# A fused attention and mixture-of-experts layer: who fetches the tiles of expert rows, how many result buffers there are, and where the last batch's parts stand

### Which function is being tuned?

```python
def attn(x, Wkqv, bkqv, Wp, bp):                     # x: 4 x 512 x 128, 16 heads
    y = einsum('bnd,hde->bhne', x, Wkqv) + bkqv[None, :, None, :]
    k, q, v = y[..., :128], y[..., 128:256], y[..., 256:]       # v has 8 columns
    A = softmax(where(tril, q @ k.T / sqrt(128), -inf))
    return (A @ v).reshape(B, N, 128) @ Wp + bp

def ffn(xf, ...):                                    # 2048 tokens, 8 experts, 2 chosen
    probs = softmax(_ln(xf, router_ln_scale, router_ln_bias) @ router_w.T + router_b)
    topw, topi = top_k(probs, 2); topw = topw / sum(topw)
    gates = zeros((T, E)).at[arange(T)[:, None], topi].set(topw)
    def expert(ls, lb, W1, B1, W2, B2):              # hidden width 512
        return gelu(_ln(xf, ls, lb) @ W1.T + B1) @ W2.T + B2
    return einsum('te,etd->td', gates, vmap(expert)(...))

x = layernorm(x + attn(x, ...))
x = layernorm(x + ffn(x, ...))
```

### What does the change do?

The fetch of a tile leaves GpSimd's program. SyncE reads the tile's first slot number into a register and starts a plain DMA of 128 consecutive rows. The result buffers y_s, and their semaphores, are eight, not four. The last batch's parts stand at other places of the tile loop; its eight sends of rows follow one another after the scatter of tile 4; in the tile loop TensorE transposes tile k + 3 after layer two, and VectorE makes that tile's low part after the hidden bias. Part of the last batch's norm moves from GpSimd to VectorE.

```diff
@@ -27,7 +27,7 @@
 V_ALL_AT = 2 * TB * N + 2 * (JT + 1) * P + 4 * JT + 4 * JT + 3 * N // 2 + N + 8 * JT + H + NT * H + 2 * VC
 SLOTS = 128 * 152
 ZW = D + 2
-NZ = 16
+NZ, NY = 16, 8
 EPS_LN, EPS_MOE = 1e-5, 1e-6
 MASKED = -1e30
 P_SCALE = float(np.log(64.0))
@@ -68,7 +68,6 @@
 X_AT = {b - 1: b for b in range(1, B)}
 V_AT = {3: 2, 5: 3, 6: 4, 7: 5, 8: 6, 9: 7}
 PREP_AT = {4 + 2 * e: e for e in range(E)}
-FETCH_AT = {51 + t: t for t in range(LEVELS[0])}
 TABLE_AT = {43: ("count", 0), 44: ("experts", 0), 45: ("slots", 0), 59: ("count", 1), 60: ("experts", 1), 61: ("slots", 1)}
 
 
@@ -335,13 +334,11 @@
 
 
 
-        TILE_PE = {(0, "T"): ["P"], (1, "L1"): ["N"], (1, "T"): ["A"], (2, "L1"): ["C"], (4, "L1"): ["G"], (4, "T"): ["J"], (6, "T"): ["Q"]}
-        TILE_ACT = {(1, "gelu"): ["A"], (4, "hi"): ["G"], (5, "gelu"): ["Y"], (7, "hi"): ["H"]}
-        TILE_DVE = {(0, "y"): ["E"], (1, "lo"): ["N"], (2, "h"): ["C", "S"], (3, "y"): ["Z"], (4, "y"): ["R1", "R2"], (5, "h"): ["R3", "R4"],
-                    (6, "y"): ["R5"], (7, "h"): ["R6"], (7, "y"): ["count"], (8, "h"): ["experts"], (8, "y"): ["slots"]}
-        TILE_POOL = {0: ["V"], 5: [0, 1, 2, 3], 6: [4, 5, 6], 7: [7], 10: ["F"]}
-        EARLY_FETCH = range(LEVELS[0], LEVELS[1] - 2)
-        TILE_FETCH = {t: [LEVELS[1] - 2 + t] for t in range(2)} | {t: [t + 9] for t in range(LEVELS[1] - 9, NK - 9)}
+        TILE_PE = {(0, "T"): ["P"], (1, "L1"): ["N"], (1, "L2"): ["A"], (1, "T"): ["C"], (3, "T"): ["G"], (4, "L1"): ["J"], (5, "T"): ["Q"]}
+        TILE_ACT = {(1, "first"): ["A"], (3, "gelu"): ["G"], (4, "first"): ["Y"], (5, "gelu"): ["H"]}
+        TILE_DVE = {(0, "y"): ["E"], (1, "first"): ["N"], (2, "first"): ["C", "S"], (2, "y"): ["Z"], (4, "h"): ["R1", "R2"], (5, "first"): ["R3", "R4"],
+                    (5, "h"): ["R5"], (6, "h"): ["R6"], (7, "h"): ["count"], (8, "h"): ["experts"], (9, "h"): ["slots"]}
+        TILE_POOL = {0: ["V"], 4: list(range(2 * JT)), 10: ["F"]}
         X1_AT = 14
         FIRST_OF_LEVEL = {0: 0, LEVELS[0]: 1, LEVELS[1]: 2}
         LATE = B - 1
@@ -375,6 +372,19 @@
                 wait(sp, s_lbs, e)
                 sp.dma_start(w1_rows[:], w1[e].rearrange("(c h) d -> h c d", c=HC)).then_inc(s_w1r_in, 16)
 
+            def fetch_tile(k):
+
+                if k in FIRST_OF_LEVEL:
+                    level = FIRST_OF_LEVEL[k]
+                    sp.wait_ge(s_tab, level + 1)
+                    for b in ((0, 1), (2,), (3,))[level]:
+                        for i in range(2):
+                            sp.wait_ge(s_sent[b][i], 16 * JT)
+                if k >= NZ:
+                    sp.wait_ge(s_yout[(k - NZ) % NY], 16 * ((k - NZ) // NY) + 16)
+                first = sp.value_load(tile_slots[0:1, k:k + 1], min_val=0, max_val=SLOTS - P)
+                sp.dma_start(z_in[:, k % NZ, :], slots[bass.ds(first, P), :]).then_inc(s_zin[k % NZ], 16)
+
             sp.wait_ge(s_clear, 1)
             for e in range(E):
                 load_weights(e)
@@ -394,9 +404,14 @@
                 sp.wait_ge(s_t, G - 12 + 4 * q)
                 e = HEAD_AT[4 * q] // 2
                 sp.dma_start(b1_b[:, e:e + 2, :], b1_dram[e:e + 2].unsqueeze(0).to_broadcast([P, 2, HID])).then_inc(s_b1_in, 16)
-
-            for i in range(4):
-                sp.wait_ge(s_yout[i], 16 * len(range(i, NK, 4)))
+                if q == 0:
+                    for k in range(LEVELS[0]):
+                        fetch_tile(k)
+
+            for k in range(LEVELS[0], NK):
+                fetch_tile(k)
+            for i in range(NY):
+                sp.wait_ge(s_yout[i], 16 * len(range(i, NK, NY)))
             for b in (0, 2):
                 sp.dma_start(*load_y(b)).then_inc(s_yin[b], 16)
             for b in range(B):
@@ -489,8 +504,15 @@
                 link(pool.tensor_tensor(rstd_z[:, b, :], var_eps[:, b, :], neg_half[:], ALU.pow))
                 pool.tensor_tensor(offset_z[:, b, :], neg_mean[:, b, :], rstd_z[:, b, :], ALU.mult).then_inc(s_rstd_z[b], 1)
 
+            def late_rstd():
+
+                pool.wait_ge(s_mv[LATE], 1)
+                pool.tensor_tensor(rstd_z[:, LATE, :], var_eps[:, LATE, :], neg_half[:], ALU.pow).then_inc(s_rstd_z[LATE], 1)
+
             def first_rstd(b):
                 pool.wait_ge(s_rstd_z[b], 1)
+                if b == LATE:
+                    pool.tensor_scalar(neg_mean[:, b, :], mv[:, b, :, 0], -1.0, None, ALU.mult)
                 link(pool.tensor_scalar(var_eps[:, b, :], mv[:, b, :, 1], 1.0, EPS_LN, ALU.mult, ALU.add))
                 link(pool.tensor_tensor(rstd[:, b, :], var_eps[:, b, :], neg_half[:], ALU.pow))
                 pool.tensor_tensor(offset[:, b, :], neg_mean[:, b, :], rstd[:, b, :], ALU.mult).then_inc(s_sums, 1)
@@ -513,24 +535,10 @@
                 pool.indirect_dma_start(slots, bass.IndirectOffsetOnAxis(slot_i[:, b * JT + j, i:i + 1], 0),
                                         z[i][:, j, :], None).then_inc(s_sent[b][i], 16)
 
-            def fetch_tile(k):
-
-                if k in FIRST_OF_LEVEL:
-                    level = FIRST_OF_LEVEL[k]
-                    pool.wait_ge(s_b1w, 16)
-                    pool.wait_ge(s_tab, level + 1)
-                    for b in ((0, 1), (2,), (3,))[level]:
-                        for i in range(2):
-                            pool.wait_ge(s_sent[b][i], 16 * JT)
-                if k >= NZ:
-                    pool.wait_ge(s_yout[(k - NZ) % 4], 16 * ((k - NZ) // 4) + 16)
-                pool.indirect_dma_start(z_in[:, k % NZ, :], None, slots,
-                                        bass.IndirectOffsetOnAxis(tile_slots[:, k:k + 1], 0)).then_inc(s_zin[k % NZ], 16)
-
             def send_y(k):
 
                 pool.wait_ge(s_ys, k + 1)
-                pool.indirect_dma_start(y_dram, bass.IndirectOffsetOnAxis(z_in[:, k % NZ, D:D + 1].bitcast(i32), 0), y_s[:, k % 4, :], None).then_inc(s_yout[k % 4], 16)
+                pool.indirect_dma_start(y_dram, bass.IndirectOffsetOnAxis(z_in[:, k % NZ, D:D + 1].bitcast(i32), 0), y_s[:, k % NY, :], None).then_inc(s_yout[k % NY], 16)
 
             def add_projection_bias(b):
                 if b == 0:
@@ -559,8 +567,6 @@
                 if k in SENDS:
                     for n in SENDS[k][1]:
                         send_rows(SENDS[k][0], n)
-                if k in FETCH_AT:
-                    fetch_tile(FETCH_AT[k])
                 if k in X_AT or k == B - 1:
                     add_projection_bias(k)
                 if k in PREP_AT:
@@ -569,19 +575,15 @@
                     bias_product(PREP_AT[k])
             mask_probabilities(G - 1)
 
-            for t in EARLY_FETCH:
-                fetch_tile(t)
             for k in range(NK):
                 send_y(k)
                 for name in TILE_POOL.get(k, []):
                     if name == "V":
-                        both_rstd(LATE)
+                        late_rstd()
                     elif name == "F":
                         first_rstd(LATE)
                     else:
                         send_rows(LATE, name)
-                for t in TILE_FETCH.get(k, []):
-                    fetch_tile(t)
             for b in range(B):
                 last_rstd(b)
 
@@ -728,9 +730,9 @@
                         tanh_of_margins(LATE)
 
             for k in range(NK):
+                late(k, "first")
                 if k + 3 < NK:
                     tileT_hi(k + 3)
-                late(k, "hi")
                 act.wait_ge(s_hT, k + 1)
                 wait(act, s_y, k - 1)
                 act.activation(hT[:, k % 2, :], hT_bank[k % 2], ACT.Gelu).then_inc(s_g, 1)
@@ -864,7 +866,11 @@
 
             def first_moments(b):
                 dve.wait_ge(s_xpre, b + 1)
-                moments(b, xs[:, b * JT:(b + 1) * JT, :]).then_inc(s_mv[b], 1)
+                ins = moments(b, xs[:, b * JT:(b + 1) * JT, :])
+                if b == LATE:
+                    link(ins)
+                    ins = dve.tensor_scalar(var_eps[:, b, :], mv[:, b, :, 1], 1.0 + EPS_MOE, EPS_LN * EPS_MOE, ALU.mult, ALU.add)
+                ins.then_inc(s_mv[b], 1)
 
             def save_last_half():
                 dve.wait_ge(s_pv, G // 4)
@@ -875,7 +881,7 @@
                 dve.wait_ge(s_rstd_z[LATE], 1)
                 dve.wait_ge(s_sent[LATE - 1][0], 16 * JT)
                 for j in range(JT):
-                    ins = dve.tensor_scalar(z[0][:, j, 0:D], xs[:, LATE * JT + j, :], rstd_z[:, LATE, j:j + 1], offset_z[:, LATE, j:j + 1], ALU.mult, ALU.add)
+                    ins = dve.tensor_scalar(z[0][:, j, 0:D], xs[:, LATE * JT + j, :], mv[:, LATE, j, 0:1], rstd_z[:, LATE, j:j + 1], ALU.subtract, ALU.mult)
                 ins.then_inc(s_z, 1)
 
             def compare_logits(b, bk):
@@ -1056,9 +1062,9 @@
 
             def add_last_bias(k, e):
                 dve.wait_ge(s_y, k + 1)
-                if k >= 4:
-                    dve.wait_ge(s_yout[k % 4], 16 * (k // 4))
```

(25 more changed lines are left out.)

### What does the profiler show before the change?

The page is one execution under the profiler, slowest core; times in us unless marked ns, Lnnn a source line. Parts: engine busy times, 40 slices in busy tenths (PEclk is TensorE's granted clock), DMA queues, the critical chain, the costliest instruction groups (busy, mean ns, idle before and its releaser), DMA issues.

```text
span 477.2 us, 9185 instructions
## 1 busy us (share of the span) xinstructions
PE 418.6 (88%) x2814; PEld 340.9 (71%) x2814; DVE 297.3 (62%) x1055; ACT 221.2 (46%) x402; POOL 314.9 (66%) x581
## 2 busy tenths in 40 slices
PE   4899998989999999999999999998997799999200
PEld 3697877768786787787778887776775677777100
DVE  7765768667677664747984757884777244444080
ACT  2454545546365454464554555454443254443222
POOL 4189467584774777674679789688747677776231
PEclk9999999999999999999999999999999799999855
DMA  8900444474800000000001010220101112111242
GB/s 275 299 1 1 153 166 169 154 265 149 223 3 0 14 18 12 7 2 1 7 13 53 26 57 16 59 68 28 42 34 51 40 46 57 50 51 46 66 159 61
DMA packets 26221, 35.09 MB, mean 74 GB/s; under 512 B 3008, under 2 KB 15712, under 8 KB 26176
## 3 DMA queue, kind: packets, MB, share of 16 engines
q1 hardware_dynamic: 21024, 25.13, 16.1%
q0 software_dynamic: 3520, 7.29, 4.9%
q10 hardware_dynamic: 1632, 2.10, 1.3%
HBM read 18.64 MB, written 15.87 MB: 72 GB/s over the span
## 4 chain that ended last, share of the span: by engine, by line
PE 60%; DVE 11%; POOL 11%; issue 8%; DMA 4%; ACT 3%; DVEq 0%; POOLq 0%; ACTq 0%; SPq 0%
PE ps_o L1177 7%; PE ps_sT L1164 7%; PE ps_sT L1124 6%; PE ps_sT L1125 6%; PE ps_sT L1123 6%; PE ps_rows L1139 6%; PE ps_sT L1354 4%; PE ps_t L1123 3%; POOL expert_rows L533 2%; POOL z_in L527 2%; PE ps_t L1125 2%; PE ps_t L1124 2%; DVE row_scratch L779 2%; POOL diag L480 2%; POOL p L463 1%
## 5 line engine op out<-in xcount | busy, mean ns | idle before, releaser
L779 DVE CUSTOM_DVE_ANT_0 row_scratch<-ps_rows,causal_row 128x256 bf16<-128x256 f32 (+3 forms) x256 | 110.3, 486 | 57.2 <-PE ps_rows L1139 56.8
L623 ACT ACTIVATE p<-ps_sT,p_bias 128x512 f32<-128x512 f32 x64 | 44.0, 688 | 110.5 <-PE ps_sT L1164 110.5
L1124 PE MATMUL ps_sT<-t_lo,xt_hi 128*128 128x512 f32 (+3 forms) x256 | 83.0, 324 | 0.0
L1125 PE MATMUL ps_sT<-t_hi,xt_lo 128*128 128x512 f32 (+3 forms) x256 | 82.9, 324 | 0.0
L1123 PE MATMUL ps_sT<-t_hi,xt_hi 128*128 128x512 f32 (+3 forms) x256 | 81.8, 320 | 0.2 <-ACT p L623 0.2
L463 POOL TENSOR_SCALAR_AFFINE_SELECT p<-p 128x256 f32<-128x256 f32 x128 | 50.6, 420 | 47.3 <-ACT p L624 46.8
L1164 PE MATMUL ps_sT<-diag,onesr 128*128 128x512 f32 (+1 forms) x192 | 72.6, 378 | 3.5 <-POOL diag L481 3.5
L480 POOL TENSOR_TENSOR diag<-ident,shift 128x512 fp32r<-128x512 f32 x64 | 67.6, 1056 | 5.1 <-POOL shift L477 0.2
L770 DVE SCALAR_TENSOR_TENSOR t_lo<-ps_t,t_bias,t_hi 128x512 fp32r<-128x512 f32 x64 | 47.8, 747 | 31.1 <-ACT t_hi L617 31.1
L617 ACT ACTIVATE t_hi<-ps_t,t_bias 128x512 fp32r<-128x512 f32 x64 | 44.0, 688 | 39.0 <-PE ps_t L1125 38.9
L624 ACT ACTIVATE p<-ps_sT,p_bias 128x768 f32<-128x768 f32 x64 | 57.2, 894 | 0.0
(11 more groups left out here) (246 smaller groups left out, 775.2 us busy)
## 6 DMA issues: line engine op xcount, KB each, us to landing
slots<-z_lo SPq DMA_DIRECT2D x8, 1040.0 KB
w_raw<-in_w1T SPq DMA_DIRECT2D x8, 256.0 KB, 2.6
w_rows<-in_w SPq DMA_DIRECT2D x8, 256.0 KB, 3.0
w_s<-in_w2T SPq DMA_DIRECT2D x8, 256.0 KB, 5.3
b_b<-hidden_biases SPq DMA_DIRECT2D x4, 512.0 KB
slots<-z_hi SPq DMA_DIRECT2D x8, 195.0 KB
wkT<-in_wkT SPq DMA_DIRECT2D x4, 258.0 KB, 6.3
wqT<-in_wqT ACTq DMA_DIRECT2D x4, 256.0 KB, 5.8
```

Of the source, the lines that this page charges most:

```text
L779: ins = dve.tensor_tensor_reduce(row_scratch[:, bk, at:at + n], ps_rows[:, bk, at:at + n], causal_row[:, N - n:N], 1.0, 2 * MASKED, ALU.ad ...
L1124: pe.matmul(dst, lhs[0], rhs[1], start=False, stop=False)
L1125: return pe.matmul(dst, lhs[1], rhs[0], start=False, stop=stop)
```

### How long did it take before?

| what | before |
|---|---|
| median of three runs | 478.39 us (478.19 to 478.45) |
| the profiled execution: its own time, its span | 479.13 us, 477.2 us |
| TensorE (PE) busy | 418.6 us, 88% |
| VectorE (DVE) busy | 297.3 us, 62% |
| ScalarE (ACT) busy | 221.2 us, 46% |
| GpSimd (POOL) busy | 314.9 us, 66% |
| fetches of tiles by GpSimd, L527 | 39, 0.988 us each |
| scatters of results by GpSimd, L533 | 39, 0.976 us each |

### Faster or slower?

The kernel now needs 1.6% less time.

| what | before | after |
|---|---|---|
| median, same chip | 478.42 us (478.19 to 478.78) | 471.02 us (470.53 to 471.46) |
| ratio, 95% interval | 1 | 0.984 (0.9825 to 0.9856) |
| the profiled execution: its own time, its span | 479.13 us, 477.2 us | 471.28 us, 469.3 us |
| GpSimd (POOL) busy | 314.9 us | 275.1 us |
| indirect DMAs of GpSimd | 110 | 71 |

What follows compares the result with a forecast made beforehand. The prediction took TensorE's own round to bound the expert stage, as long as GpSimd's. It summed 478.4 - 3 (late rounds) - 5 (last batch's idle time) = 470.4 us and forecast 470.3 us, range 463 to 475 us.

Steps and rivals of the forecast that it cites:

- the side: Whole kernel: the change was forecast to make it faster, chance 0.90; within 0.2% 0.04, slower 0.06.
- the round: TensorE's late tiles in the expert stage: round falls from 2.55 to 2.45 us, 3 us over some 30 tiles.
- the stall: Last batch routed and sent: eight buffers, sends in one run, earlier parts give back about 5 of 7.4 us TensorE idle.
- the end: Last stage of the kernel: forecast not to change, so no gain was counted there.
- GpSimd's alternation of fetch and scatter: Expert stage: falls from 2.56 to 1.28 us a tile, mostly without showing in the time, as TensorE's round is as long.
- the wait for the hidden bias: Expert stage: part of TensorE's round, as VectorE adds the bias after splitting the next tile; the new order removes it.
- my 2.45 us: Late tiles: estimated TensorE round, from 2.33 us in the last tiles with the tile's transpose now inside it.
- the four result buffers filling up: Last batch's stretch: named with sends and scatters sharing GpSimd for TensorE's 7.4 us idle; about 5 us to come back.
- the rest: Last batch's stretch: what remains of 7.4 us idle after about 5 us returns, kept by VectorE, busy 12.40 us.
- The slow side I named: Last batch: eight sends hold scatters, VectorE's parts crowd, TensorE starves, clock falls, fetches come later; about 481 us; slower 0.06.

### Why was the prediction right, and where it was not?

The time (470.3 us forecast, 471.02 us measured) and the side were right, but three steps of the sum were off and their errors cancelled: the round lost 2.4 us where 3 us of gain were forecast, and the stall gave 2.3 us and the end 3.2 us more than forecast. That the number came within 0.7 us of the measured one was luck.

**The main cause of the outcome.** Two gains and one loss. First, TensorE no longer stands still while the last batch is routed and sent, and by the result of tile 14 the kernel is 7.3 us ahead. The last row send starts at 362.9 us and not at 369.4 us, so the wait of 3.23 us for tile 16 is gone, and with it the slow clock behind it; and the waits of tile transposes for VectorE's low parts fell from 4.0 to 1.35 us. From the result of tile 0 to that of tile 14 TensorE stood idle for 8.4 us of 48.1 us before and for 2.6 us of 40.6 us after, 5.8 us less, and was busy for 1.7 us less with nearly the same work, for the most part because of the clock. This comes from the new places and the eight buffers: with them and GpSimd's old fetches the result of tile 12 also stood at 372.0 us, while SyncE's fetch with the old places left a wait of 2.5 us and tile 12 at 378.0 us. Second, GpSimd's drain (the last instruction of its queue) is 3.2 us shorter, as GpSimd issues 39 indirect DMAs fewer. Third, 2.4 us are lost in the late tiles, whose round is 0.11 us longer, since the tile's transpose now stands between layer two and the hidden transposes and so delays the gelu.

**That GpSimd's alternation of fetch and scatter (2.56 us a tile) sets nothing by itself**, since TensorE's round is as long: right. The two were level: the chain of the kernel before passes over GpSimd for three rounds of 2.56 us, from 394.8 to 402.5 us, and over TensorE after it. With SyncE's fetch alone, GpSimd had half of that work and the round stayed at 2.56 us.

**That the late round shrinks from 2.55 to 2.45 us and 30 tiles give 3 us**: this step failed, and in its sign. I took the wait for the hidden bias on VectorE for a part of the round and put the tile's transpose in its place as something cheaper. The hidden bias is no part of it: in the program the bias of a tile is added a whole round before that tile's hidden transposes, and with VectorE's new order but the transposes at their old place in the late tiles the round was 2.57 us, with VectorE's old order 2.56 us. What closes the loop is layer two, hidden transposes, gelu, layer two. From the hidden transposes to the next layer two it takes some 1.39 us in the full rounds of every kernel, so all depends on the step from layer two to the hidden transposes. It was 1.16 us before (411.58 to 412.74 us) and 1.32 us after (402.48 to 403.80 us), since the change put the tile's transpose into it; at its old place, behind the hidden transposes, it ran while the gelu ran. The round grew from 2.56 to 2.67 us. The size of my 2.45 us was wrong too: I added the transpose to the 2.33 us of the last tiles, where that step is 0.96 us. In the last tiles it is 0.20 us shorter than in a full round, and the transpose is not the reason, as the round from 437.35 us had none and still took 1.16 us for it; what is absent from the last rounds alone is TensorE's read of a later tile's expert number into a register (no run took it out alone). 2.33 + 0.20 us and some 0.15 us for the transpose give the measured round. With the old place in the late tiles alone the last tile came 3.0 us earlier and the kernel took 0.9777 of the time before.

**That eight buffers, earlier parts and sends in one run give back 5 us of 7.4 us of idle time**: TensorE's busy time in the 30 us from 350 us did rise by 5.0 us, from 22.56 to 27.59 us, but the account of the idle time was only half right. I laid it to the sends and the scatters, which share GpSimd, and to the four result buffers filling up, and left VectorE the rest. In the trace of the kernel before no instruction waits for a result buffer in this part; 4.0 us are waits of the tile's transpose for VectorE's low part, and 3.2 us the wait for tile 16 behind the last send. The second is what I had in mind, and it went to nothing. The first fell to 1.35 us. The clock I had not counted: layer two took 1.91 us behind the wait in place of 1.13 us. With the clock the lead was 7.3 us by tile 14.

**What each part gave** is shown in part. With four buffers, and all else as changed, tile 9 waited 4.0 us for a buffer and tile 12 came 3.4 us later in the profiled execution: the buffers matter because the sends in one run hold the scatters up. By the times the cost of four buffers isn't clear of the noise (ratio 0.987, 0.9827 to 0.9913, where the change has 0.984). With the transposes at their old place, and VectorE's low parts in their new, later one, TensorE stood still behind VectorE's table work for up to 1.6 us at a time and tile 8 came 4.9 us later. Eight buffers with the old places were not run. The gains of the parts don't add up, as each hole hides others.

**That the last stage does not change**: wrong, by 3.2 us. I looked at the work of the last stage and not at what ends the program. GpSimd's drain took 9.320, 7.440 and 6.135 us with 110, 87 and 71 indirect DMAs in the program, whatever else was changed (6.133 to 6.135 us in four further kernels with 71, 9.318 us in another with 110). It starts after GpSimd's last computation, so it is hidden up to the moment when the outputs have landed: in the changed kernel SyncE's own drain stands at 467.3 us and the end at 469.2 us, so 1.9 us of it still show. "VectorE: DVE Perf Modes" of the Trainium skill (The DRAIN you can't avoid) tells of drains of about 12 ns on all five engines that come from the code ahead of and behind a kernel. Of the five drains at the end of this program SyncE's, at 13 ns, agrees with that; VectorE's took 0.28 us, TensorE's 0.78 us, ScalarE's 1.67 us and GpSimd's 6 to 9 us, so for them the measurement decides. Whether they are the drains that the page means, no run shows.

**The slow side I named**, sends in one run that starve TensorE, did not come: the granted clock stayed at 1.00 from 350 to 380 us. The scatters behind the eight sends were issued from 364.2 us on, one every 1.26 us, and the eight buffers carried tiles 5 to 12 meanwhile.

What stays open: the kernel with SyncE's fetch alone was 5.2 us faster by the medians, and the drain explains 3.2 us. Its result of tile 0 came 1.3 us earlier, but kernels with the same program up to tile 0 differ by up to 1.0 us there, so that GpSimd's missing fetches shorten the attention stage isn't shown. The cause of the drain's length inside GpSimd was not looked into either, only its dependence on the number of indirect DMAs.

### What carries over to other kernels?

In a loop of several engines, write down which instructions lie between one start of the slowest dependence and the next; a move of one short transpose by one place was worth 0.11 us a round in either direction. A short round at the end of a loop is no measure of a full one until each thing that it lacks is known. The best place can differ by stage: while another engine is crowded, an instruction that depends on it belongs behind the work that doesn't. Look at the last instructions of every queue as well as at the chain of work: here the last 5 us of the kernel were neither compute nor output.

### What did the hardware show that I had not expected?

GpSimd's drain at the end of the program grows by 0.082 us with each indirect DMA of 128 rows that it has issued: 6.135 us for 71, 7.440 us for 87, 9.320 us for 110, although the last of them had landed some 18 us before the drain began (442.00 us and 3.09 us on the chain after the change, against 462.9 us). On SyncE a fetch of 128 rows of 520 bytes with an address from a register took 0.34 us of the queue (median of 39), behind a read of the address into the register of 0.27 us, and landed in 1.9 us; on GpSimd the indirect fetch of the same rows took 0.98 us and landed in 2.5 us.
